# Graph network on 100,000 nodes: dense node rows, first-occurrence search and gate spreading moved between stages

**Profile.** How to read it: one execution, slowest core, us unless ns; L and a number is a source line. 1 busy time by engine, 2 the same in 40 slices (tenths; PEclk the granted TensorE clock), 3 DMA queues, 4 the chain that set the end, 5 groups by cost and what they waited for, 6 DMA issues and landing times. The chain is left out here.

```text
span 10486.9 us, 127924 instructions
## 1 busy us (share of the span) xinstructions
PE 5368.2 (51%) x23101; PEld 4378.2 (42%) x23101; DVE 6692.1 (64%) x16290; ACT 4205.6 (40%) x10018; POOL 6862.4 (65%) x6787
## 2 busy tenths in 40 slices
PE   4220036554456666444457776766666656662222
PEld 1000035553334444222246666666666644442222
DVE  5767755556877666555566666766999955553333
ACT  1668834442235555444433333333555533331111
POOL 1767757776753333677777777776555567777777
PEclk9555567775567777555555555555666666665555
DMA  3000034442234444222211111111232244442222
GB/s 128 8 22 7 7 94 126 126 126 64 51 73 95 98 95 97 69 69 70 72 27 27 27 27 27 27 28 36 96 99 98 93 123 137 138 138 69 62 60 51
DMA packets 902118, 757.18 MB, mean 72 GB/s; under 512 B 553764, under 2 KB 644715, under 8 KB 898635
## 3 DMA queue, kind: packets, MB, share of 16 engines
q1 hardware_dynamic: 701356, 576.43, 18.2%
q0 software_dynamic: 200704, 180.15, 8.2%
HBM read 471.18 MB, written 296.54 MB: 73 GB/s over the span
## 5 line engine op out<-in xcount | busy, mean ns | idle before, releaser
L2547 DVE CUSTOM_DVE_ANT_0 att_junk<-bank,att_away 128x512 f32<-128x512 f32 x1568 | 973.5, 686 | 120.9 <-PE bank L2710 105.9
L1044 POOL DMA_INDIRECT ga_ends<-x_tab,ga_src_i x392 | 389.0, 992 | 808.7 <-PE bank L1968 488.4
L995 PE MATMUL bank<-att_payload,att_match 128*128 128x68 f32 x3136 | 626.9, 385 | 193.6 <-DVE att_payload L2563 97.2
L995 PEld LDWEIGHTS bank<-att_payload,att_match 128*128 128x128 f32 x3136 | 614.5, 300 | 230.3 <-issue 230.3
L471 POOL DMA_INDIRECT half_sorted<-ka_out_row,ka_put_i x392 | 397.6, 1014 | 282.6 <-ACT ka_put_i L604 167.7
L1044 POOL DMA_INDIRECT gb_ends<-h_tab,gb_src_i x392 | 433.5, 1106 | 149.0 <-issue 118.6
L674 POOL DMA_INDIRECT edges<-kb_out_row,kb_put_i x392 | 423.7, 1081 | 154.5 <-issue 122.4
L1482 POOL DMA_INDIRECT x_tab<-mb_run,mb_put_i x392 | 401.0, 1023 | 147.6 <-issue 101.0
L3551 PE MATMUL bank<-ident,sb_pay 128*65 128x128 f32 x392 | 109.4, 433 | 744.9 <-DVE sb_pay L3438 744.9
L1044 POOL DMA_INDIRECT ma_ends<-in_x,ma_src_i x392 | 379.5, 968 | 154.0 <-issue 140.1
L2498 POOL DMA_INDIRECT attn_tab<-att_new,att_put_i x392 | 387.4, 988 | 135.7 <-issue 117.7
(11 more groups left out here) (505 smaller groups left out, 20141.2 us busy)
## 6 DMA issues: line engine op xcount, KB each, us to landing
da_agg<-attn_tab SPq DMA_DIRECT2D x98, 288.0 KB, 2.9
attn_tab<-ka_attn_start SPq DMA_DIRECT2D x24, 1152.0 KB, 30.2
x_tab<-ma_wide SPq DMA_DIRECT2D x98, 260.0 KB
ma_xn<-in_x SPq DMA_DIRECT2D x98, 256.0 KB, 3.5
h_tab<-ma_n_out SPq DMA_DIRECT2D x98, 256.0 KB
ga_same<-same_next SPq DMA_DIRECT2D x98, 256.0 KB
ga_xn<-x_tab SPq DMA_DIRECT2D x98, 256.0 KB
attn_x<-ga_n_out SPq DMA_DIRECT2D x98, 256.0 KB, 2.1
```

The source lines that it names most:

```text
L995: ins = self.nc.tensor.matmul(bank[:, u * w:(u + 1) * w], self.match[s][:, t, u * P:(u + 1) * P], self.payload[s][:, t, :], start=(t == 0) ...
L1044: nc.gpsimd.indirect_dma_start(dst, None, table, bass.IndirectOffsetOnAxis(ap=index[:, q:q + 1], axis=0)).then_inc(sem, 16)
L2547: ins = nc.vector.tensor_tensor_reduce(junk[h % 2][:, q, :], logit_t[h % 2][:], away[s][:, q, :], 1.0, -2.0 * BIG, ALU.subtract, ALU.max, ...
```

**Timings so far.**

- median of three runs: 10,493.85 us
- the profiled execution: 10,488.62 us, span 10,486.9 us
- VectorE busy: 6,692.1 us (64%)
- GpSimd busy: 6,862.4 us (65%)
- TensorE busy: 5,368.2 us (51%)
- ScalarE busy: 4,205.6 us (40%)
- mean granted TensorE clock: 0.602
- `spread_mean`: GpSimd's scatters: 401.0 us busy, 147.6 us idle before them
- `first_gate`: GpSimd's gathers: 389.0 us busy, 808.7 us idle before them, 488.4 of it until TensorE's transposes
- `first_gate`, single steps: copy 0.59, relu 0.69, transposes 1.06, gate matmul 1.63 to 1.91, product 0.69, carry 0.15, bias and relu 0.42 and 0.43 us
- `spread_mean`, edge network, once in two blocks: even block: attribute copy 0.26, first matmul 1.22 us; odd block: ScalarE 0.61, 0.42, 0.42, 0.51, VectorE 0.42, second matmul 1.23 us
- `second_gate`: GpSimd's gathers and scatters: 433.5 and 389.1 us busy, 149.0 and 122.4 us idle

**Task.**

```python
x = layernorm(x + mean_conv(x, edge_weight1, src, dst))          # L0: mean of weighted x[src] per dst, two matmuls
# L1, twice (h from x, then from h):
msg = sigmoid((x @ Wk)[dst] + (x @ Wq)[src]) * (x @ Wv)[src]
h = relu((segment_sum(msg, dst) + x @ Ws + b) @ Wl + bl)
x = layernorm(x + h)
x = layernorm(x + attention(x, edge_index, edge_attr_16))        # L2: edge network on 16 attributes, softmax over src
x = layernorm(x + weighted_sage(x, src, dst, edge_weight))       # L3: twice
```

**Change tried.** Sheets of the flags stage, the search, the dense rows and the order of the first gate change together. Lines that only rename or make room are left out.

In the flags and weights stage (`segments`), the sixteen edge attributes now go through the same transposes as the other sheets, so that they lie ready in `attr` on chip, and 25 sheets replace 9:

```diff
-        SHEETS = ((src, st["src_key"], 0), (key, st["dst_key"], 0), (prev, st["is_head"], 1),
-                  (after, st["is_tail"], 1), (w1, st["w_mean"], 0), (row, st["head_row"], 0), (ce, st["coef"][:, :, 1], 0),
-                  (cs, st["coef"][:, :, 0], 0), (own_share, st["share"], 0))
-        BANK_OF = (5, 6, 7, 5, 6, 7, 5, 6, 7)
+        def attribute(f):
+            return row_in[:, :, 4 + f], st["attr"][:, :, f], 0
+        SHEETS = ((src, st["src_key"], 0), (key, st["dst_key"], 0), *(attribute(f) for f in range(0, 3)),
+                  (prev, st["is_head"], 1), (after, st["is_tail"], 1), *(attribute(f) for f in range(3, 6)),
+                  (w1, st["w_mean"], 0), *(attribute(f) for f in range(6, EF)), (row, st["head_row"], 0),
+                  (ce, st["coef"][:, :, 1], 0), (cs, st["coef"][:, :, 0], 0), (own_share, st["share"], 0))
...
-            sheet(1)
+            for k in range(5):
+                sheet(k)
             pe.wait_ge(flags_ready, 1)
             pe.wait_ge(ready, 4)
             column(bank[3][0:B, 0:B], deg, 0).then_inc(turned, 1)
```

The first-occurrence search (`Leaders`), which was all on VectorE in `spread_mean`, is now run by `second_gate`; it is split between ScalarE (`count`) and VectorE (`find`):

```diff
+    def stage(self, act, n, s):
         nc = self.nc
+        if not fresh(n):
+            act.wait_ge(self.found, n - 1)
+            act.wait_ge(self.turned, n - 1)
+            act.wait_ge(self.counted, n - 1)
...
+        nc.scalar.activation(self.tiles_before[s][:, 0:1], self.st["src_key"][:, bass.ds(n * G, 1)], ACT.Copy, scale=0.0)
+        nc.scalar.activation(self.minus[s][:], self.st["src_key"][:, cols], ACT.Copy, scale=-1.0)
+        nc.scalar.activation(self.keys[s][:], self.st["src_key"][:, cols], ACT.Copy).then_inc(self.staged, 1)
...
+    def count(self, act, n, s):
+        nc = self.nc
+        act.wait_ge(self.turned, n + 1)
+        act.wait_ge(self.staged, n + 1)
...
+        for q in range(1, G):
+            ins = nc.scalar.activation(self.apart[:, q, 0:q * P], self.banks[s][:, 0:q * P], ACT.Abs,
+                                       bias=self.minus[s][:, q:q + 1])
+        ins.then_inc(self.far, 1)
+        act.wait_ge(self.far, n + 1)
+        for q in range(1, G):
+            ins = nc.scalar.activation(self.apart[:, q, 0:q * P], self.apart[:, q, 0:q * P], ACT.Relu, scale=-1.0,
+                                       bias=self.st["one"][:], accum_out=self.tiles_before[s][:, q:q + 1])
+        ins.then_inc(self.counted, 1)
+    def find(self, dve, n, s):
+        nc = self.nc
+        dve.wait_ge(self.counted, n + 1)
+        for q in range(G):
+            ins = nc.vector.scalar_tensor_tensor(out=self.within[:, q, :], in0=self.banks[s][:, q * P:(q + 1) * P],
+                                                 scalar=self.keys[s][:, q:q + 1], in1=self.st["earlier"][:],
+                                                 op0=ALU.is_equal, op1=ALU.mult)
+        ins.then_inc(self.matched, 1)
+        dve.wait_ge(self.matched, n + 1)
+        nc.vector.reduce_sum(self.before[:], self.within[:], AX_X).then_inc(self.steps, 1)
+        dve.wait_ge(self.steps, n * 3 + 1)
+        nc.vector.tensor_tensor(self.total[:], self.before[:], self.tiles_before[s][:], ALU.add).then_inc(self.steps, 1)
+        dve.wait_ge(self.steps, n * 3 + 2)
+        nc.vector.tensor_scalar(self.moved[:], self.total[:], 0.0, OUTSIDE, ALU.is_gt, ALU.mult).then_inc(self.steps, 1)
+        dve.wait_ge(self.steps, n * 3 + 3)
+        nc.vector.tensor_tensor(self.st["src_put"][:, bass.ds(n * G, G)], self.keys[s][:], self.moved[:], ALU.add
```

`mean_runs` writes the dense rows to a table of their own as well:

```diff
                     load_same(*ahead(n, i, s, 2))
+                one_node.store(sp, st["x1_node"], n, i, s)
                 store_wide(n, i, s)
```

`spread_mean` loses the search and takes over the dense node rows (load, two layers, residual, normalisation, store to `attn_x`), with the root as a logarithm and an exponential. The chain within a block is `n_turn`, `node.copy`, `n_hide`, `n_relu`, `n_multiply`, `n_add`, `n_squares`, `n_reduce`, `n_root`, `n_scale`. Its steps on SyncE, VectorE, ScalarE and TensorE:

```diff
             def step(n, i, s, first, last):
                 if there(n + 2, BLOCKS):
+                    load_x(*ahead(n, i, s, 2))
                     load(*ahead(n, i, s, 2))
-                mlp.load_attr(sp, n, i, s, first, last)
...
+                node.store(sp, st["attn_x"], n, i, s)
...
+            def step(n, i, s, first, last):
+                n_reduce(n)
                 mlp.vector_before(dve, i, s, first)
-                dve.wait_ge(turned, n + 1)
...
-                ld.find(steps, match, keys[s], (st["src_put"][:, bass.ds(n * G, G)],))
...
+                n_scale(n, i, s)
+                if there(n + 1, BLOCKS):
+                    n_add(*ahead(n, i, s, 1))
+            n_add(0, 0, 0)
             over_pairs(dve, BLOCKS, step)
...
+            def step(n, i, s, first, last):
+                more = there(n + 1, BLOCKS)
+                if more:
+                    node.copy(act, n + 1, node_turn)
+                n_root(n)
+                if more:
+                    n_relu(n + 1)
                 if there(n + 2, BLOCKS):
                     index(*ahead(n, i, s, 2))
                 mlp.scalar(act, i, s, first)
+                if more:
+                    n_squares(*ahead(n, i, s, 1))
...
+            def step(n, i, s, first, last):
+                more = there(n + 1, BLOCKS)
+                if more:
+                    n_turn(*ahead(n, i, s, 1))
                 mlp.tensor_before(pe, i, s, first)
+                if more:
+                    n_hide(n + 1)
                 mlp.tensor_after(pe, i, s, first)
-            turn(0, 0)
+                if more:
+                    n_multiply(n + 1)
```

The edge network beside it stages its attributes from the chip and not from memory:

```diff
         ins.then_inc(self.kept, 1)
+    def stage(self, act, g):
+        self.nc.scalar.activation(self.attr[:], self.st["attr"][:, bass.ds(g * GT, GT), :], ACT.Copy
+                                  ).then_inc(self.staged, 1)
     def scalar(self, act, g, s, first):
         nc, bank = self.nc, self.st["bank"]
...
         nc, bank = self.nc, self.st["bank"]
         if s == 0:
-            pe.wait_ge(self.attr_in, 16 * (g + 1))
+            pe.wait_ge(self.staged, g + 1)
             if not first:
```

`first_gate` loses the dense node rows. Its near rows are loaded whole into `near`, and ScalarE copies 64 of each 65 columns into `ends`. ScalarE, VectorE and TensorE start the next blocks two ahead:

```diff
         ends = [ph.sb(f"ends{s}", [P, G, 129]) for s in (0, 1)]
+        near = [ph.sb(f"near{s}", [P, G, 65]) for s in (0, 1)]
...
             def load_near(n, i, s):
                 if not fresh(n):
-                    sp.wait_ge(turned, n - 1)
+                    sp.wait_ge(near_put, n - 1)
                     hold(sp, ph.passed)
-                run = st["x1_run"][bass.ds(back(n) * P, P)].rearrange("p (t w) -> p t w", t=G)
-                sp.dma_start(ends[s][:, :, 0:D], run[:, :, 0:D]).then_inc(near_in[s], 16)
+                sp.dma_start(flat(near[s][:]), st["x1_run"][bass.ds(back(n) * P, P)]).then_inc(near_in[s], 16)
...
             def step(n, i, s, first, last):
                 if there(n + 2, BLOCKS):
                     load_near(*ahead(n, i, s, 2))
+                    load_same(*ahead(n, i, s, 2))
                 sp.wait_ge(finished, n + 1)
                 hold(sp, ph.passed)
                 sp.dma_start(run_rows(st["h1_tab"], back(n)), flat(out[s][:])).then_inc(stored[s], 16)
-                if not fresh(n, 1):
...
+                if there(n + 2, BLOCKS):
+                    spread_near(*ahead(n, i, s, 2))
+                if there(n + 1, BLOCKS):
                     weigh(*ahead(n, i, s, 1))
                     add_up(*ahead(n, i, s, 1))
-                    n_add(*ahead(n, i, s, 1))
+                finish(n, i, s)
...
+            def put_near(n, i, s):
+                act.wait_ge(near_in[s], 16 * (i + 1))
+                if not fresh(n):
+                    act.wait_ge(turned, n - 1)
+                nc.scalar.activation(ends[s][:, :, 0:D], near[s][:, :, 0:D], ACT.Copy).then_inc(near_put, 1)
...
-            def step(n, i, s, first, last):
-                more = there(n + 1, BLOCKS)
+            def step(n, i, s, first, last):
                 if there(n + 2, BLOCKS):
-                    index(*ahead(n, i, s, 2))
-                if more:
-                    node.copy(act, n + 1, node_turn)
-                    copy(*ahead(n, i, s, 1))
-                n_root(n)
-                if more:
-                    n_relu(n + 1)
-                    open_gate(*ahead(n, i, s, 1))
-                    locate(*ahead(n, i, s, 1))
-                    n_squares(*ahead(n, i, s, 1))
+                    copy(*ahead(n, i, s, 2))
+                    locate(*ahead(n, i, s, 2))
+                    open_gate(*ahead(n, i, s, 2))
+                if there(n + 4, BLOCKS):
+                    index(*ahead(n, i, s, 4))
+                    put_near(*ahead(n, i, s, 4))
...
                 pe.wait_ge(gathered[s], 64 * (i + 1))
-                pe.wait_ge(near_in[s], 16 * (i + 1))
+                pe.wait_ge(near_put, n + 1)
...
-            n_turn(0, 0, 0)
+                if there(n + 2, BLOCKS):
+                    turn(*ahead(n, i, s, 2))
+                    produce(*ahead(n, i, s, 2))
```

`second_gate` gets the same `near` copy and the search, at the ends of its steps on VectorE, ScalarE and TensorE:

```diff
                     weigh(*ahead(n, i, s, 1))
                     add_up(*ahead(n, i, s, 1))
+                ld.find(dve, n, s)
...
                 if more:
                     open_gate(*ahead(n, i, s, 1))
                 place(n, i, s)
+                if there(n + 2, BLOCKS):
+                    put_near(*ahead(n, i, s, 2))
```

(81 more changed lines are left out.)

303 lines of the change are left out of this document (130 added, 173 removed).

**Outcome.** The edit cost 7.1% of the run time.

The changed kernel took 11,228.72 us (median of 8 runs, 11,224.89 to 11,240.89), the kernel before 10,492.65 us (median of 8, 10,482.19 to 10,499.44). The ratio is 1.0705, with a 95% interval from 1.0693 to 1.0716: 736 us slower. The prediction said 11,300 us, with a range from 11,080 to 11,450.

A forecast was written before the change was run, and what follows sets the result against it. The prediction took serial orders across engines in `spread_mean` and `first_gate` to bound the kernel, with GpSimd pacing `second_gate`: 10,494 + 630 + 160 + 10 = 11,300 us (rounded), range 11,080 to 11,450.

The forecast's parts named there:

- ring in `first_gate`: In `first_gate`, all engines wait in turn through store and near load: 14.1 us a block, 1,380 us against 1,222, +160 us.
- chain of the dense rows: In `spread_mean`, dense rows run serially with edge network steps between: 12.2 us a block, 1,195 us against 563, +630 us.
- TensorE's own 7 us a block: Rival in `first_gate`: no ring closes, 690 us; with `spread_mean` at scatter pace about 9,970 us; chance of faster 0.06.
- Sixteen more sheets in `segments`: In `segments`, 16 more sheets were to add some 10 us.
- `second_gate` with the search: `second_gate` was to stay, narrowly, at GpSimd's pace, with the search in VectorE's idle time; no time added.
- The whole-row loads: Loads of whole rows were to lie off the path; no time added.
- the first term: In `spread_mean`, the serial dense rows with the edge network's steps between: +630 us.
- the second: In `first_gate`, all engines waiting in turn through store and near load: +160 us.
- the third: In `segments`, 16 more sheets: some +10 us.

**Why the prediction was right.**

**The main cause.** The change took the dense node rows out of `first_gate` and put them into `spread_mean`, where they run as a serial chain through four engines with no overlap between blocks. GpSimd's four scatters had paced that stage at 5.7 us a block; the chain takes 10.6 us in even blocks and 12.7 us in odd ones (the edge network beside it takes two blocks for one turn, most of it in the odd one), and the stage went from 580 to 1,174 us (+594 of the +737 us of the span). With the same work, but the copy, the two matmuls and the relu of a block done before the squaring of the block ahead of it, the stage took 761 us and the kernel 433 us less. So the order costs 413 of the 594 us, of which a higher granted clock (0.71 for 0.59) can have given at most some 93, an estimate from TensorE's busy times of 581 and 488 us; what the other 181 us are was not tested. Another +118 us came from a ring in `first_gate`, told below.

**The chain of the dense rows, forecast at +630 us, was right in kind and 36 us too long.** I took the chain of `first_gate` without its gate steps, 9.5 us, and added what the edge network puts into it, 1.6 and 3.7 us, for a mean of 12.2 us a block, 1,195 us; measured were 11.6 us, 1,141 us for 98 blocks, and some 33 us at the stage's two ends that I had not counted. The stage before was 580 us long and not 563, since my window began 19 us after the last gather of the stage ahead of it. The 36 us are these three and the rounding of the forecast. How much of it is the edge network was tested: with the dense rows' second matmul ahead of the edge network's matmul the blocks lost 1.25 and 2.52 us and the kernel 215 us.

**The ring in `first_gate`, forecast at +160 us, was right in kind and 42 us too long.** ScalarE ends its step by copying near rows four blocks ahead, and SyncE issues their load only behind the store of a block that VectorE finishes last of all. That closes a ring through all engines: forecast at 14.1 us a block, 13.75 us in the block read and 13.6 in the mean, 1,334 us against 1,216 for the stage. The gate matmul was reckoned at 2.5 us, and the next step began 1.87 us after it; the way from the finished block to the load's issue was reckoned at 1.0 us and took 1.1 and 1.4. ScalarE waited 920.9 us for those rows. With the load issued four blocks ahead the kernel took 10,895.65 us, 333 us less.

**What I had said lies behind that ring was wrong.** The prediction gave "TensorE's own 7 us a block" as the pace if the ring did not close. It left out a second ring. The first scan moved two blocks ahead, but its flags share a buffer with the second scan, which frees it two blocks back. With the near rows ahead `first_gate` took 1,025 us and not 700. Only with the first scan's half of the flags also loaded ahead did it take 689 us, 7.0 us a block, and the kernel 10,550.54 us. The number of 7 us came out, but not as TensorE's own: its matmuls were busy for 494 us in the 702 around that stage, and the prediction showed no working for it. The error did not touch the forecast, since the longer ring covered the shorter one.

**Both together.** With the near rows' load four blocks ahead and the dense rows' front half ahead, the kernel took 10,490.3 us, the time of before: `first_gate` was 192 us shorter than before and `spread_mean` some 180 us longer.

**What was to cost little cost less.** Sixteen more sheets in `segments`, forecast at +10 us, cost nothing that can be seen: TensorE did 108 matmuls there and not 44, ScalarE was busy 22.7 us and not 11.3, and the window that holds the stage was 67.5 us long and not 67.0; VectorE's work in it was 41.2 us both times, and the sheets ran beside it. `second_gate` with the search stayed at GpSimd's pace, though narrowly: VectorE's busy time rose from 600 to 819 us and ScalarE's from 455 to 789 in 1,087 us, and the stage grew by 10 us. The whole-row loads moved no stage by more than 10 us.

The sum of the forecast was 71 us too high: 36 from the first term, 42 from the second and 10 from the third, less 24 in the stages that I had left at their times; the rest is rounding.

The prediction used durations of steps in one stage for the same steps in another. That held for the copy (0.58 us), relu (0.69), hidden matmul (2.02 and 2.07) and VectorE's passes (0.69), but not for the second matmul: its eight parts took a median of 275 ns each and 118.7 us in all 98 blocks in `first_gate` before, at a mean granted clock of 0.71, and 421 ns and 187.8 us in `spread_mean` after, at 0.59. That is 0.7 us a block more than where the chain had been read. The sum was still 0.6 us a block too long, so other terms were too large, and in part the errors cancelled by luck.

**What to carry to other kernels.**

Before moving work from a full stage into the idle time of another, lay out the order in which each engine does it there: busy shares (VectorE 78%, ScalarE 22% and TensorE 41% in `spread_mean` before) say that work fits, but a block's chain through engines that each work in a fixed order can set the pace unless some of its steps run a block ahead. When a loop is made to run further ahead, everything that it reads must be loaded as far ahead: look for loads issued behind a wait for a finished block, and for a buffer that two consumers at different distances share, since the slower one ties the faster one down. If an experiment gives back only half of what was expected, look in its own list of waits for the next ring before looking for another cost.

**What the runs showed of the hardware that was not expected.**

A stage's granted clock did not follow how much TensorE did in it. In `first_gate` of the changed kernel the mean was 0.61 with matmuls busy for 425 us in 1,334; with the near rows loaded ahead it was 0.50 (the lower level, 1.2 GHz) with 476 us in 1,025, and with the flags ahead too 0.50 with 494 us in 702. In `spread_mean` it was 0.59 with 581 us in 1,174, and with the dense rows' front half ahead 0.71 with 488 us in 761. The higher clock brought the ring little: the gate matmuls' median was 1,061 ns in both, and a block's mix and transposes took 1.81 and 0.81 us against 1.97 and 1.06 us. What makes the difference in clock was not tested.

Loads of whole rows landed sooner here, though little waited for that. `second_gate`'s near rows landed in 2.9 us (median) as 256-byte pieces and in 2.1 us as whole rows (the stage's share of busy DMA engines was 0.27 and 0.24), and SyncE needed a median of 337 ns in place of 560 ns to issue `sage_second`'s load of its own rows. In the whole program the packets under 512 B fell from 553,764 to 153,140, and the DMA packets from 902,118 to 589,304.

In the ring the near rows, 130 KB, landed 2.05 and 2.15 us after the issue in two blocks of the changed kernel. The Trainium skill, "DMA: Bandwidth & Descriptors", section "Anatomy of one DMA — SWDGE (gpsimd) path", gives a fixed cost of about 2.0 us and a small term by bytes for GpSimd's path, by which 130 KB would take 2.3 us, an estimate. This trace, with SyncE's loads, is near it. The flags' 256 KB broadcast load took 3.2 us (median).

The root by logarithm and exponential took the table loads of ScalarE out of the dense rows. Before, `first_gate` had two a block, 1,283 ns each, 251 us in all; after, only `second_gate` has them in every block. One of the two did stand in the chain before. It came after the relu and held the gate back; VectorE's product, for which its next pass over the dense rows had to wait, stood still 210.8 us in the 98 blocks for the gate:

```profile
3505.39 1.63 PE L1976 MATMUL bank<-ga_ends_t,w_gate 128*128 128x512 f32 x2
...
3506.34 1.28 ACT L1915 ACT_TABLE_LOAD   x1
...
3507.63 0.59 ACT L1915 ACTIVATE ga_gate<-bank 64x512 f32<-64x512 f32 x1
...
3508.25 0.69 DVE L1813 TENSOR_TENSOR ga_pay<-ga_gate,bank 64x512 f32<-64x512 f32 x1 [2.33 <-ACT ga_gate L1915]
```

By these lines the gate matmul ended at 3,507.02 us and the load at 3,507.62, so in this block the load cost some 0.6 us; no run took the load out alone. The Trainium skill, "ScalarE: Activation LUTs", section "Table sets: the hidden batching unit", says that logarithm followed by exponential needs one load, which the trace bears out: `spread_mean` has one load in its 98 blocks. Its section "What ACT_TABLE_LOAD costs" gives 1,283 ns for the load, as measured here, and 1,380 ns more for a drain, which this trace does not show: in the kernel before, the next activation started 0.02 us after the load's end (3,503.28 + 1.28, 3,504.58 us).
